# Two graph layers over 206,250 sorted edges: the edge group on 127 partitions instead of 128

**Trace summary.** The page is one execution under the profiler, slowest core; times in us unless marked ns, Lnnn a source line. Parts: engine busy times, 40 slices in busy tenths (PEclk is TensorE's granted clock), DMA queues, the critical chain, the costliest instruction groups (busy, mean ns, idle before and its releaser), DMA issues.

```text
span 4164.6 us, 105693 instructions
## 1 busy us (share of the span) xinstructions
PE 3761.3 (90%) x30382; PEld 3256.1 (78%) x30382; DVE 2326.0 (56%) x5943; ACT 1510.8 (36%) x4210; POOL 3074.4 (74%) x3246
## 2 busy tenths in 40 slices
PE   7988888888888888888799999999999999999998
PEld 6777777777777777777678888888888888888887
DVE  6555555555555555555645555555555555555576
ACT  4333333333333333333443333333333333333354
POOL 7777777777777777777457777777777777777775
PEclk9999999999999999999889999999999999999998
DMA  3111111111111111111134444444444444444443
GB/s 95 40 39 39 40 39 40 39 39 40 39 40 39 40 39 39 40 39 40 38 112 118 119 118 118 117 118 118 119 119 118 117 118 118 119 118 118 115 125 96
DMA packets 208849, 331.25 MB, mean 80 GB/s; under 512 B 73021, under 2 KB 156664, under 8 KB 208792
## 3 DMA queue, kind: packets, MB, share of 16 engines
q0 software_dynamic: 129040, 238.05, 23.1%
q1 hardware_dynamic: 79752, 92.49, 7.6%
HBM read 323.09 MB, written 7.22 MB: 79 GB/s over the span
## 4 chain that ended last, share of the span: by engine, by line
POOL 41%; issue 34%; PE 10%; DMA 9%; DVE 4%; POOLq 1%; ACT 0%; DVEq 0%; SPq 0%; ACTq 0%
POOL kvg L471 41%; DMA kvg<-kv_table,idx 7%; PE bank L1358 2%; PE bank L1377 1%; PE bank L1367 1%; DVE prod L1015 1%; PE bank L1394 1%; DVE msg L1039 1%; DMA kvg<-in_x_dram,idx 1%; PE bank L1197 1%; PE bank L1351 1%; PE bank L1208 1%; PE bank L1257 0%; DVE S L745 0%; PE bank L1240 0%
## 5 line engine op out<-in xcount | busy, mean ns | idle before, releaser
L471 POOL DMA_INDIRECT kvg<-kv_table,idx x1613 | 1525.2, 946 | 517.2 <-issue 467.4
L471 POOL DMA_INDIRECT kvg<-in_x_dram,idx x1613 | 1527.0, 947 | 492.4 <-issue 487.5
L762 DVE TENSOR_TENSOR_SCAN scan<-keepC,scan,bank 96x512 f32<-96x512 bf16 x404 | 515.3, 1276 | 489.4 <-PE bank L1208 489.4
L1197 PE MATMUL bank<-ident,kvg 128*96 128x128 f32 x3232 | 450.2, 283 | 222.1 <-DMA kvg<-in_x_dram,idx 212.2
L1197 PEld LDWEIGHTS bank<-ident,kvg 128*96 128x96 f32 x3232 | 365.5, 163 | 286.0 <-DMA kvg<-in_x_dram,idx 212.6
L1358 PE MATMUL bank<-ident,S 128*64 128x128 f32 x3232 | 438.4, 280 | 124.9 <-DVE S L745 122.6
L1004 DVE TENSOR_TENSOR prod<-kvg,bank 128x384 f32<-128x384 f32 x404 | 223.1, 552 | 526.6 <-DMA kvg<-kv_table,idx 394.3
L1358 PEld LDWEIGHTS bank<-ident,S 128*64 128x64 f32 x3232 | 349.1, 138 | 213.3 <-issue 213.3
L1257 PEld LDWEIGHTS bank<-S,scanE 128*96 128x96 f32 x3232 | 339.7, 166 | 217.2 <-issue 214.7
L551 ACT COPY scanE<-bank 128x384 f32<-128x384 f32 x404 | 193.1, 478 | 751.6 <-PE bank L1249 751.6
L1377 PE MATMUL bank<-qwin,scan 64*128 64x96 f32 x3232 | 461.4, 284 | 0.0
(11 more groups left out here) (163 smaller groups left out, 5117.9 us busy)
## 6 DMA issues: line engine op xcount, KB each, us to landing
ea<-in_edge_attr_dram SPq DMA_DIRECT2D x402, 192.0 KB
kvg<-in_x_dram,idx POOLq DMA_INDIRECT x1613, 2.5
kvg<-kv_table,idx POOLq DMA_INDIRECT x1613
kv_table<-stage SPq DMA_DIRECT2D x6, 672.0 KB, 3.3
xN<-in_x_dram SPq DMA_DIRECT2D x6, 336.0 KB, 3.3
out_dram<-stage SPq DMA_DIRECT2D x5, 384.0 KB
src_all<-in_src_groups_dram SPq DMA_DIRECT2D x1, 804.0 KB
stage<-in_dst_groups_dram SPq DMA_DIRECT2D x1, 804.0 KB
```

Of the source, the lines that this page charges most:

```text
L471: pool.indirect_dma_start(out=to[:, r, j, :], out_offset=None, in_=table, in_offset=bass.IndirectOffsetOnAxis(ap=idx[:, r, j:j + 1], axis= ...
L762: dve.tensor_tensor_scan(out=scan[:, r % 2, :], data0=keepC[:, r % 2, :], data1=bank[2 + r % 2][0:D, :], initial=scan[:, (r + 1) % 2, GE - ...
L1197: pe.matmul(bank[0][0:D, j:GE:J], xg[:, r, j, 0:D], ident[:, :], start=True, stop=True)
```

**Timings so far.**

| | us |
|---|---|
| median of 2 runs | 4165.46 (4160.03 to 4170.89) |
| span of the profiled execution | 4164.6 |
| TensorE matmul busy | 3761.3 (90%) |
| GpSimd busy | 3074.4 (74%) |
| VectorE busy | 2326.0 (56%) |
| ScalarE busy | 1510.8 (36%) |
| hardware-generated DMA queue, share of 16 engines' span | 7.6% |
| software-generated DMA queue (the gathers), the same | 23.1% |

**Reference program.**

```python
# layer 1
agg_sum = segment_sum(x[src], dst);  h_mean = agg_sum / maximum(deg, 1)
out1 = batch_norm(x @ W_self1 + h_mean @ W_neigh1)
hp = relu(x @ W_pool + b_pool);      agg_max = segment_max(hp[src], dst)
out2 = batch_norm(x @ W_self2 + h_max @ W_neigh2)
x = layernorm(x + leaky_relu(out1 + out2))
# layer 2
Q, K, V = x @ Wq + bq, x @ Wk + bk, x @ Wv + bv       # 6250 x 96, 8 heads of 12
Eh = edge_attr @ We + be                              # 206250 x 96
score = exp(clip(sum(K[src] * Q[dst] / sqrt(12) * Eh, per head), -5, 5))
h = segment_sum(V[src] * score, dst) / (segment_sum(score, dst) + 1e-6)
x = layernorm(x + h)
```

**Modification.** The edge tiles get 127 partitions (P), the node tiles keep 128 (PN, in the place of P wherever nodes are meant). A group is 508 edges: 406 whole groups and one of 2 edges, in 102 turns. The tails of the loads by rows of four fall away, as the last group has fewer than four edges. The strip of nodes finished in each turn is 61 wide instead of 62, and the late part of the last layer begins at turn 90 instead of 89.

```diff
@@ constants
-P = 128
+PN = 128
+P = 127
 J = 4
 GE = P * J
 FULL = E // GE
 TAIL = E - FULL * GE
...
-NT = -(-N // P)
+NT = -(-N // PN)
...
-SW = N // TURNS + 1
+SW = 61
...
-T0 = 89
+T0 = 90
...
+EDGES_IN = 48 if TAIL >= J else 32
@@ the index arrays
             def edges(to, main, tail, done):
                 n = tail.shape[0]
-                sp.dma_start(to[:, 0:FULL * J], main).then_inc(done, 16)
-                sp.dma_start(to[0:n // J, FULL * J:(FULL + 1) * J],
-                             tail[0:n // J * J].rearrange("(p j) -> p j", j=J)).then_inc(done, 16)
+                sp.dma_start(to[0:P, 0:FULL * J], main).then_inc(done, 16)
+                if n >= J:
+                    sp.dma_start(to[0:n // J, FULL * J:(FULL + 1) * J],
+                                 tail[0:n // J * J].rearrange("(p j) -> p j", j=J)).then_inc(done, 16)
...
@@ the last group's edge features
                 elif g == FULL:
                     e0, whole = FULL * GE, TAIL // J
-                    sp.dma_start(ea[0:whole, r, :, :].rearrange("p j c -> p (j c)"),
-                                 edge_attr[e0:e0 + whole * J, :].rearrange("(p j) c -> p (j c)", j=J)
-                                 ).then_inc(s_tail, 16)
-                    sp.wait_ge(s_tail, 16)
+                    if whole:
+                        sp.dma_start(ea[0:whole, r, :, :].rearrange("p j c -> p (j c)"),
+                                     edge_attr[e0:e0 + whole * J, :].rearrange("(p j) c -> p (j c)", j=J)
+                                     ).then_inc(s_tail, 16)
+                        sp.wait_ge(s_tail, 16)
@@ an example of the matmuls
-                        pe.matmul(bank[0][0:D, j:GE:J], xg[:, r, j, 0:D], ident[:, :], start=True, stop=True)
+                        pe.matmul(bank[0][0:D, j:GE:J], xg[:, r, j, 0:D], ident[0:P, 0:P], start=True, stop=True)
```

More of the change, by code:

```diff
@@ L29 @@
 W = 64
-NT = -(-N // P)
-NFULL = N // P
-NTAIL = N - NFULL * P
-NP = NT * P
+NT = -(-N // PN)
+NFULL = N // PN
+NTAIL = N - NFULL * PN
+NP = NT * PN
 K7 = 7
-KC = K7 * P
+KC = K7 * PN
 NK = NT // K7
@@ L71, in build @@
         kv_table = nc.dram_tensor("kv_table", (NP, 2 * D), F32, kind="Internal").ap()
-        xN = sb("xN", [P, NT, D])
-        stage = sb("stage", [P, NT, 2 * D])
+        xN = sb("xN", [PN, NT, D])
+        stage = sb("stage", [PN, NT, 2 * D])
         xT = sb("xT", [DSUM, NP])
-        acc = sb("acc", [P, 2, NP])
+        acc = sb("acc", [PN, 2, NP])
         flat = stage[:, :, :].rearrange("p t c -> p (t c)")
-        spare, nxt, dsts, prv, tmpE = (flat[:, n * NG * J:(n + 1) * NG * J] for n in range(5))
+        spare, nxt, dsts, prv, tmpE = (flat[0:P, n * NG * J:(n + 1) * NG * J] for n in range(5))
         nxt_i, dst_i, prv_i = nxt.bitcast(I32), dsts.bitcast(I32), prv.bitcast(I32)
@@ L85, in build @@
         rel = sb("rel", [P, NG, 2, J])
-        keep = sb("keep", [P, NG, J], BF16)
+        keep_all = sb("keep", [PN, NG, J], BF16)
+        keep = keep_all[0:P, :, :]
         base_i = sb("base_i", [1, NG], I32)
@@ L96, in build @@
         scanE = sb("scanE", [P, 2, J, D])
-        ea = sb("ea", [P, R, J, D])
+        ea_all = sb("ea", [PN, R, J, D])
+        ea = ea_all[0:P, :, :, :]
         xwin = sb("xwin", [DSUM, 2, W])
@@ L102, in build @@
         stC = scan[0:W, :, :]
-        prod = sb("prod", [P, 2, J * D])
+        prod_all = sb("prod", [PN, 2, J * D])
+        prod = prod_all[0:P, :, :]
         sc = sb("sc", [P, 2, J * H])
         msg = sb("msg", [P, 2, J, DMSG])
[L107 to L110, removed]
+        ident = sb("ident", [PN, PN])
+        identb = sb("identb", [PN, PN], BF16)
+        first_row = sb("first_row", [PN, PN])
+        iotaW = sb("iotaW", [PN, W])
         w_self1 = sb("w_self1", [D, D])
@@ L119, in build @@
         gb = sb("gb", [D, 4])
-        eps_col = sb("eps_col", [P, 2])
-        ones_col = sb("ones_col", [P, 1])
+        eps_col = sb("eps_col", [PN, 2])
+        ones_col = sb("ones_col", [PN, 1])
         warm = sb("warm", [1, 1])
@@ L131, in build @@
         shs = sb("shs", [D, 1])
-        small = keep[:, :, :].rearrange("p g j -> p (g j)").bitcast(F32)
+        small = keep_all[:, :, :].rearrange("p g j -> p (g j)").bitcast(F32)
         lnst = small[:, 0:K7 * 6].rearrange("p (k c) -> p k c", k=K7)
@@ L138, in build @@
         nz = small[:, 320:320 + K7 * H].rearrange("p (k h) -> p k h", k=K7)
-        hn = prod[:, :, :].rearrange("p b c -> p (b c)")[:, 0:K7 * D].rearrange("p (k c) -> p k c", k=K7)
+        hn = prod_all[:, :, :].rearrange("p b c -> p (b c)")[:, 0:K7 * D].rearrange("p (k c) -> p k c", k=K7)
         share_rest = prod[0:D, 1, 0:REST]
@@ L160, in build @@
         same_head = kvg[0:D, 0, :, :].rearrange("p j c -> p (j c)")[:, 0:DMSG]
[L162 to L167, removed]
+        bank = [ctx.enter_context(nc.psum_tensor(f"bank{k}", [PN, 512], F32)) for k in range(8)]
+        iota1 = bank[7][0:P, 512 - W:512]
+        iota2 = [bank[2 + b][0:P, J * D:J * D + W] for b in range(2)]
+        weight_p = [bank[6 + b][0:P, 512 - J * H:512].rearrange("p (j h) -> p j h", j=J) for b in range(2)]
         s_x = [sem(f"s_x_part{k}") for k in range(NK)]
@@ L333, in _ @@
                 sp.dma_start(xN[:, i * K7:i * K7 + tiles, :],
-                             x[i * KC:i * KC + tiles * P, :].rearrange("(t p) c -> p t c", p=P)).then_inc(s_x[i], 16)
+                             x[i * KC:i * KC + tiles * PN, :].rearrange("(t p) c -> p t c", p=PN)).then_inc(s_x[i], 16)
                 if i == 2:
@@ L337, in _ @@
                         sp.dma_start(w[:, :], v[:, :]).then_inc(s_w, 16)
-            sp.dma_start(xN[0:NTAIL, NFULL, :], x[NFULL * P:N, :]).then_inc(s_x[NK - 1], 16)
+            sp.dma_start(xN[0:NTAIL, NFULL, :], x[NFULL * PN:N, :]).then_inc(s_x[NK - 1], 16)
             for w, v, b in ((w_kv[:, 0:D], Wk, bk), (w_kv[:, D:2 * D], Wv, bv),
@@ L382, in store_rows @@
                 sp.wait_ge(s_yfin, t1)
-                sp.dma_start(out[t0 * P:t1 * P, :].rearrange("(t p) c -> p t c", p=P), y[:, t0:t1, :]
+                sp.dma_start(out[t0 * PN:t1 * PN, :].rearrange("(t p) c -> p t c", p=PN), y[:, t0:t1, :]
                              ).then_inc(s_yout, 16)
@@ L423, in _ @@
             sp.wait_ge(s_yfin, NT)
-            sp.dma_start(out[NFULL * P:N, :], y[0:NTAIL, NFULL, :]).then_inc(s_yout, 16)
+            sp.dma_start(out[NFULL * PN:N, :], y[0:NTAIL, NFULL, :]).then_inc(s_yout, 16)
             sp.wait_ge(s_yout, 16 * (QUADS // 2 + 3))
@@ L430, in _ @@
                     load_ends(c, s_ends2)
-                    sp.dma_start(ea[0:EC, 0, 0, :], edge_attr[bass.ds(c * EC, EC), :]).then_inc(s_ends2, 16)
+                    sp.dma_start(ea_all[0:EC, 0, 0, :], edge_attr[bass.ds(c * EC, EC), :]).then_inc(s_ends2, 16)
                 def store(i, tiles):
                     sp.wait_ge(s_fin, i * K7 + K7)
-                    sp.dma_start(out[bass.ds(i * KC, tiles * P), :].rearrange("(t p) c -> p t c", p=P),
+                    sp.dma_start(out[bass.ds(i * KC, tiles * PN), :].rearrange("(t p) c -> p t c", p=PN),
                                  xN[:, bass.ds(i * K7, tiles), :]).then_inc(s_out, 16)
@@ L440, in _ @@
                 store(NK - 1, K7 - 1)
-                sp.dma_start(out[NFULL * P:N, :], xN[0:NTAIL, NFULL, :]).then_inc(s_out, 16)
+                sp.dma_start(out[NFULL * PN:N, :], xN[0:NTAIL, NFULL, :]).then_inc(s_out, 16)
                 sp.wait_ge(s_out, 16 * (NK + 1))
@@ L454, in _ @@
             pool.affine_select(out=ident[:, :], in_=ident[:, :], compare_op=ALU.not_equal, fill=1.0, base=0,
-                               pattern=[[-1, P]], channel_multiplier=1).then_inc(s_iden, 1)
+                               pattern=[[-1, PN]], channel_multiplier=1).then_inc(s_iden, 1)
             pool.affine_select(out=first_row[:, :], in_=first_row[:, :], compare_op=ALU.is_equal, fill=0.0, base=0,
-                               pattern=[[0, P]], channel_multiplier=1).then_inc(s_iden, 1)
+                               pattern=[[0, PN]], channel_multiplier=1).then_inc(s_iden, 1)
             pool.wait_ge(s_iden, 6)
@@ L533, in _ @@
             act.copy(warm[:, :], ones_col[0:1, :])
-            act.wait_ge(s_src, 48)
-            act.copy(acc[:, 1, :], eps_col[:, 1:2].to_broadcast([P, NP])).then_inc(s_free0, 1)
+            act.wait_ge(s_src, EDGES_IN)
+            act.copy(acc[:, 1, :], eps_col[:, 1:2].to_broadcast([PN, NP])).then_inc(s_free0, 1)
             act.copy(xT[D:DSUM, :], ones_col[D:DSUM, :].to_broadcast([1, NP]))
@@ L544, in front_copy @@
                     act.wait_ge(s_scan, freed(i, r, 2))
-                    act.copy(xeC[0:D, r % 2, :], bank[0][0:D, :])
-                    act.copy(keepC[:, r % 2, :], bank[1][0:D, :]).then_inc(s_xec, 1)
+                    act.copy(xeC[0:D, r % 2, :], bank[0][0:D, 0:GE])
+                    act.copy(keepC[:, r % 2, :], bank[1][0:D, 0:GE]).then_inc(s_xec, 1)
                 def back_copy(r):
@@ L551, in back_copy @@
```

(58 more changed lines are left out.)

16 lines of the change are left out of this document (8 added, 8 removed).

**After the run.** The kernel now needs 134.2% more time.

| | before | after |
|---|---|---|
| median of 2 runs, us | 4165.46 | 9750.01 (9747.40 to 9752.62) |
| ratio (95% interval) | 1 | 2.342 (2.332 to 2.352) |
| span of the profiled execution, us | 4164.6 | 9750.9 |
| GpSimd busy, us | 3074.4 | 8326.2 |
| gathers | 2 x 1613 | 2 x 1629 |

The time was forecast as 6250 us (5550 to 6900). It came out slower, as forecast, but by 5585 us instead of 2085.

A forecast was written before the change was run, and what follows sets the result against it. The prediction took edge-feature loads on one DMA engine to bound stage 2 in place of GpSimd: 4165 + 20 (gathers) + 2046 (edge features) + 100 (index loads), about 6300 us; allowing for a faster engine, 6250 us, range 5550 to 6900.

The forecast's parts named there:

- the plain loads of edge features: Stage 2: every group's edge features come through one DMA engine, 10 us a group, 407 groups, +2046 us.
- That a prime row count puts a transfer on one DMA engine: Plain loads: the row count decides how many DMA engines share a transfer; a prime 127 gets one, 10.0 to 10.7 us.
- the largest common factor with 16: Transfers: the number of engines is the row count's largest common factor with 16, two for 106 rows, one for 127.
- the 106 and 127 rows: Edge-feature loads: 106 rows in the last group's load before, seen 5.9 us later; 127 in each load after.
- That the gathers cost about +20 us: Both edge stages: 16 more gathers a stage at 1.25 us, 40 us, less at most 24 for fewer rows: about +20.
- the one-engine rule: Gathers: if their data also go to one engine each, they land later but hide behind stage 2's new bound.
- The prediction's lower value: Edge-feature loads in stage 2: a lone engine may run nearer 22 GB/s, the stores' slope, 8.9 us a group.
- That the loads of the index arrays ahead of stage 1, on one engine too, cost +100 us: Start: three index loads of 804 KB and a fourth take some 40 us each instead of a few, +100 us.
- The way out: Whole kernel: transfers spread by bytes, not rows, so GpSimd's cadence stays the bound, 4185 us; within 2% had chance 0.09.

**Why the direction was right and the size wrong.**

The main cause, shown: an indirect gather of 127 rows holds GpSimd for 2548 ns, one of 128 rows for 945, and in the changed kernel GpSimd bounds both edge stages. With the edge features loaded by 128 rows in both, the kernel takes 9533.67 us with gathers of 127 rows and 4325.38 with gathers of 128: 5208 us for this alone, out of the 5585 that the change cost. The direction came out right in part by luck: the prediction expected nearly the whole loss from the plain loads of edge features, and with the slow gathers in place these account for 216 us.

1. **That a prime row count puts a transfer on one DMA engine: borne out, though not by the rule as worded.** With the gathers back at 128 rows, and the edge features still by 127, TensorE waits for edge features and stage 2 runs at 8.7 us a group instead of 5. The prediction named the largest common factor with 16. The gathers follow another rule, the largest divisor of the row count up to 16: with fewer rows in the gathers, 126 rows (14 engines by this rule, two by the other) took 1012 ns and 122 rows (two by both) 1684. For the 106 and 127 rows that the prediction was about, both rules give the same. The Trainium skill, DMA: Bandwidth & Descriptors, section "Why a DMA increments its semaphore by 16 and not by 1", states the rule of the largest divisor for software- and hardware-generated transfers, with an exception for some direct software-generated copies; the gather times at nine row counts and the bytes moved agree with the rule, with 127 on one engine.
2. **That the gathers cost about +20 us: wrong, and this is the step that failed.** The prediction multiplied 16 more gathers a stage by the old interval of 1.25 us and let the gather's time at most shrink with its rows. It applied the one-engine rule to the gathers too, but only to when their data land, and took that to be hidden. It did not ask what the rule does to the engine that generates the descriptors. Measured: 1.60 us more for each of 3258 gathers, 5222 us.
3. **That loads of edge features on one engine make a group of stage 2 take 10 us instead of 5, +2046 us: mechanism right, term too large, and not additive.** With gathers of 128 rows the lone engine took 8.7 us a group (190.5 KB, or 22.4 GB/s). The prediction's lower value, 8.9 us at 22 GB/s, was near this. The loads alone cost 1498 us: 5823.15 us with only the gathers back at 128 rows, less 4325.38 with the edge features back as well. In the changed kernel a group takes GpSimd 4 x 2.85 = 11.4 us, longer than 8.7, so the two bounds overlap. Loading the edge features by 128 rows, with gathers still of 127, gave back only 216 us. Those lie in one gap of GpSimd in every turn of stage 2, 2.55 us on average instead of 0.30, for which the cause stays open.
4. **That the loads of the index arrays ahead of stage 1, on one engine too, cost +100 us: right.** The first transposes of stage 1 began at 144.33 us instead of 22.45, 122 us later. Four issues among these loads held SyncE's queue for 17 to 36 us each, where none took over 2.1 before. GpSimd, which had gathered ahead, waited 89.6 us once for a buffer; with gathers and edge features by 128 rows the start cost 116.
5. **The way out, that transfers are spread by bytes and the time stays as it was: did not happen.** The forecast of 6250 us lies 427 us from 5823.15 us, the time with only the gathers back at 128 rows. It priced the plain loads and missed the slow gathers.

**What to carry to other kernels.**

Where GpSimd's gathers set the pace, look first at the row count of a gather. Take a multiple of 16 (112 rows took 947 ns, 128 took 945), and fetch a dummy row rather than one row fewer: with 127 rows wanted, fetching a dummy row as the 128th cost nothing that shows, and leaving it out cost 5208 us. When a rule about DMA engines applies, price it on both ends, the transfer and the engine that writes its descriptors, and take the larger of overlapping bounds rather than their sum.

**What the runs showed of the hardware that was not expected.**

- The time that a gather holds GpSimd follows the way its rows divide over the DMA engines and not its total rows: 991 ns for 120 rows (8 on each of 15 engines), 1218 for 125 (25 on each of 5), 1684 for 122 (61 on each of 2), 2558 for 127 (all on one). From 120 rows on that is about 13.2 ns for each row of the fullest engine. The bytes an index fetches play no part: 2548 ns with rows of 384 B and of 768 B.
- Engines without data are not left alone, by the bytes: the queue moved 7620 B more for a gather of 127 rows than its rows and 16 closing writes of 4 B hold, which is 4 B for each of 127 rows on 15 other engines. That GpSimd's time goes into writing these is the reading that fits; it was not timed apart. With no such fillers, 112 rows (7 on each of 16 engines) and 128 rows (8 on each) took the same, 947 and 945 ns. Whether the time goes by the fillers or by the rows of the fullest engine is otherwise not told apart, as both grow together in the other counts.
- With fewer than 16 engines some 45 ns come on top: 120 rows, 8 on each of 15 engines, took 991 ns, where 128 rows, 8 on each of 16, took 945.
- Data on one engine delayed a gather more than its longer instruction explains, and still cost little: gathers of 127 rows of 384 B landed 6.5 us after issue at the median instead of 2.5, while the instruction grew by 1.6. Buffers four groups deep took that up: past the start, GpSimd's gaps in stage 1 stayed at 0.31 us on average.
